# Norm phases unrolled over 16 sequences with four buffers, and another order of work on POOL

**Profile.** One profiled execution on the slowest core, in us unless ns is written; L12 is line 12 of the kernel. 1 busy time (PEld: TensorE's weight loads), 2 busy tenths in 40 slices (PEclk: granted clock), 3 DMA queues, 4 the chain that ended last, 5 costly groups with the idle time before them and its releaser, 6 DMA issues. The chain is left out here.

```text
span 4730.9 us, 87894 instructions
## 1 busy us (share of the span) xinstructions
PE 4016.5 (85%) x22303; PEld 2893.6 (61%) x22304; DVE 3552.4 (75%) x11793; ACT 2941.9 (62%) x6060; POOL 1479.9 (31%) x1533
## 2 busy tenths in 40 slices
PE   8999419539999999999999469999999899999892
PEld 6887406415555555555555258888875688888761
DVE  7887314448888888888888468888877788888774
ACT  2222104239999998989999247777763577777640
POOL 2222350243434434343444322222221222222113
PEclk9999559869999999999999679999999899999995
DMA  0000121110000000000000000000000000000001
GB/s 28 9 9 6 41 99 48 42 29 0 8 2 5 7 0 7 2 5 7 0 5 0 0 20 0 0 0 0 0 9 0 5 0 0 0 0 0 0 0 36
DMA packets 62129, 51.08 MB, mean 11 GB/s; under 512 B 8749, under 2 KB 54738, under 8 KB 61778
## 3 DMA queue, kind: packets, MB, share of 16 engines
q1 hardware_dynamic: 57938, 41.75, 2.8%
q0 software_dynamic: 4096, 8.40, 0.6%
HBM read 32.29 MB, written 17.83 MB: 11 GB/s over the span
## 5 line engine op out<-in xcount | busy, mean ns | idle before, releaser
L293 PE MATMUL bank<-a_hid,a_w_f 128*128 128x512 f32 x1024 | 481.3, 592 | 0.0
L887 ACT ACTIVATE l_pb<-l_sm,l_nmx 128x192 f32<-128x192 f32 (+1 forms) x1024 | 439.2, 433 | 16.0 <-DVE l_nmx L995 16.0
L350 ACT ACTIVATE a_hid<-bank,a_cols 128x512 f32<-128x512 f32 x512 | 350.4, 688 | 101.1 <-PE bank L46 98.0
L401 DVE TENSOR_SCALAR a_xn<-bank,a_mv,a_rstd 128x128 f32<-128x128 f32 x1024 | 349.7, 404 | 60.2 <-POOL a_rstd L482 51.6
L767 PE MATMUL bank<-l_vt,l_pt 128*128 128x64 f32 x2048 | 363.7, 270 | 21.1 <-ACT l_pt L897 21.1
L1135 POOL TENSOR_SCALAR l_ss<-l_ss 128x16 f32<-128x16 f32 x128 | 32.4, 253 | 1114.6 <-DVE l_ss L1025 1114.6
L1137 POOL TENSOR_TENSOR l_rs<-l_ss,l_mhalf 128x16 f32<-128x16 f32 x128 | 375.3, 2932 | 10.7
L480 POOL TENSOR_SCALAR a_ve<-a_mv 128x4 f32<-128x4 f32 x256 | 58.7, 229 | 936.4 <-DVE a_mv L75 925.8
L897 ACT COPY l_pt<-bank 128x512 f32<-128x512 f32 (+1 forms) x512 | 273.1, 533 | 75.5 <-PE bank L743 73.6
L767 PEld LDWEIGHTS bank<-l_vt,l_pt 128*128 128x128 f32 x2048 | 299.1, 191 | 27.9 <-ACT l_pt L897 25.4
L991 DVE CUSTOM_DVE_ANT_0 l_sm<-bank,l_band 128x192 f32<-128x192 f32 (+1 forms) x1024 | 286.8, 336 | 25.2 <-PE bank L752 16.8
(11 more groups left out here) (277 smaller groups left out, 11328.8 us busy)
## 6 DMA issues: line engine op xcount, KB each, us to landing
x_sorted<-nr_zeros SPq DMA_DIRECT2D x8, 576.0 KB, 5.3
ex_xin<-x_sorted SPq DMA_DIRECT2D x72, 64.0 KB, 1.8
y_sorted<-ex_yo SPq DMA_DIRECT2D x72, 64.0 KB, 1.5
l_xt<-in_L_attn_hidden_states SPq DMA_DIRECT2D x64, 64.0 KB, 1.7
a_w_f<-in_L_attn_Wf SPq DMA_DIRECT2D x16, 256.0 KB, 2.7
out_x<-n_xn SPq DMA_DIRECT2D x16, 256.0 KB, 2.2
ex_w<-in_L_ffn_W SPq DMA_DIRECT2D x8, 256.0 KB, 4.6
ex_b<-in_L_ffn_b SPq DMA_DIRECT2D x1, 2048.0 KB, 17.6
```

Source lines behind the costliest of these rows:

```text
L293: mm = pe.matmul(bank[:, F, :], w_f2[:, f, :], hid[:, f, :], start=(f == 0), stop=(f == FT - 1))
L350: act.activation(hid[:, f, :], bank[:, H + f % 2, :], ACT.Gelu_apprx_tanh, bias=col_f1(in_block[FF], f)).then_inc(h_done, 1)
L401: last = dve.tensor_scalar(dst[:, c, :], tiles(src)[:, c, :], mv[:, i, c, 0:1], rstd[:, i, c:c + 1], ALU.subtract, ALU.mult)
L887: a = act.activation(pb[:, (c + lag) % 2, h, L_WIN + lo:], sm[:, h, lo:], ACT.Exp, bias=nmx[:, h:h + 1], accum_out=psum[:, (c + lag) % 2, ...
```

**Starting point.**

| what | value |
|---|---|
| time, median of 3 runs | 4730.67 us (4729.82 to 4736.4) |
| span of the profiled execution | 4730.9 us |
| routing norm, first and last power start | 484.6 and 581.2 us |
| second outer norm, first add | 2645.4 us |
| last norm, first and last power start | 4638.12 and 4724.33 us |
| granted TensorE clock in the three norm phases | 0.50 |
| 500 to 540 us (40 us, routing norm) busy: PE, DVE, ACT, POOL | 21.67, 15.46, 7.74, 15.04 us |
| 4680 to 4727 us (47 us, last norm) busy: PE, DVE, ACT, POOL | 8.89, 21.78, 0.00, 19.45 us |
| whole span busy: PE, DVE, ACT, POOL | 85%, 75%, 62%, 31% |

**Task.**

```python
x = _layernorm(x + _L0_attn_ref(x, ...), axis=-1)
x = _layernorm(x + _L0_ffn_ref(x, ...), axis=-1)
x = _layernorm(x + _L1_attn_ref(x, ...), axis=-1)
x = _layernorm(x + _L1_ffn_ref(x, ...), axis=-1)
```

**Change tried.** The three phases become straight-line code over the 16 sequences, with four buffers of `y`, `st`, `mv`, `ve`, `rstd` and `xn` and four PSUM banks for the sums. In step s POOL adds sequence s and then waits for the variance of sequence s-1 and takes its power. TensorE transposes back sequence s-2 in step s instead of s-1. In the routing norm VectorE writes the normalised tile to `xw` itself, so ScalarE's copy from `xn` to `xw` and the `tok_done` semaphore are gone, and TensorE does the router product of sequence s-3 ahead of the transposes back of s-2. The increments of the semaphore `passed` go as well. What is computed stays the same.

```diff
@@ -1554,13 +1556,13 @@
         return phase_semaphore(nc, g, tag + name)
 
     x_all, xw, ident, bank = g.x, g.xw, g.ident, g.bank
-    y = sb("y", [P, 2, T])
-    st = sb("st", [P, 2, C, 6])
-    mv = sb("mv", [P, 2, C, 2])
-    ve = sb("ve", [P, C])
+    y = sb("y", [P, NB, T])
+    st = sb("st", [P, NB, C, 6])
+    mv = sb("mv", [P, NB, C, 2])
+    ve = sb("ve", [P, NB, C])
     mhalf = sb("mhalf", [P, C])
-    rstd = sb("rstd", [P, 2, C])
-    xn = sb("xn", [P, 2, C, D])
+    rstd = sb("rstd", [P, NB, C])
+    xn = sb("xn", [P, NB, C, D])
     mh_done = sem("mh_done")
     y_done = sem("y_done")
     y_mm = sem("y_mm")
...
-    out1 = sem("out1")
-    out_done = [out0, out1]
-    Y, BACK = (0, 1), (2, 3)
+    out_done = [sem("out%d" % k) for k in range(NB)]
+    Y, BACK = (0, 1, 2, 3), (4, 5, 6, 7)
     block = ctx.enter_context(nc.Block())
-
-    def there(i, c, lag):
-        return not isinstance(i, int) or 0 <= 2 * i + c - lag < B
 
     @block.tensor
     def _(pe):
-        def step(i, c):
-            n = 2 * i + c
-            p, q = c % 2, (c - 1) % 2
-            if there(i, c, 0):
-                pe.wait_ge(y_done, n + 1)
-                pe.wait_ge(xn_done, n + (START - 1))
+        for s in range(B + 2):
+            if s < B:
+                pe.wait_ge(y_done, s + 1)
+                if s >= NB:
+                    pe.wait_ge(xn_done, s - NB + 1)
                 for k in range(C):
-                    mm = pe.transpose(bank[:, Y[p], k * P:(k + 1) * P], y[:, p, k * P:(k + 1) * P], ident[:, :])
+                    mm = pe.transpose(bank[:, Y[s % NB], k * P:(k + 1) * P], y[:, s % NB, k * P:(k + 1) * P], ident[:, :])
                 mm.then_inc(y_mm, 1)
-            if there(i, c, 1) and out is None:
-                pe.wait_ge(xn_done, n + START)
-                pe.wait_ge(x_done, n + (START - 2))
-                pe.wait_ge(xw_done, n + (START - 2))
+            if s >= 2 and out is None:
+                n = s - 2
+                pe.wait_ge(xn_done, n + 1)
+                if n >= NB:
+                    pe.wait_ge(x_done, n - NB + 1)
+                    pe.wait_ge(xw_done, n - NB + 1)
                 for k in range(C):
-                    mm = pe.transpose(bank[:, BACK[q], k * P:(k + 1) * P], xn[:, q, k, :], ident[:, :])
+                    mm = pe.transpose(bank[:, BACK[n % NB], k * P:(k + 1) * P], xn[:, n % NB, k, :], ident[:, :])
                 mm.then_inc(back_mm, 1)
-
-        pair_loop(pe, step, 1)
 
     @block.gpsimd
     def _(pool):
         pool.wait_ge(mh_done, 1)
-
-        def step(i, c):
-            n = 2 * i + c
-            p = c % 2
-            if there(i, c, 0):
-                if not (isinstance(i, int) and n < 2):
-                    pool.wait_ge(y_mm, n - 1)
-                pool.tensor_tensor(y[:, p, :], x_all[:, n, :], xw[:, n, :], ALU.add).then_inc(y_done, 1)
+        for s in range(B + 1):
+            if s < B:
+                if s >= NB:
+                    pool.wait_ge(y_mm, s - NB + 1)
+                pool.tensor_tensor(y[:, s % NB, :], x_all[:, s, :], xw[:, s, :], ALU.add).then_inc(y_done, 1)
+            if s >= 1:
+                n = s - 1
                 pool.wait_ge(mv_done, n + 1)
-                pool.wait_ge(xn_done, n + (START - 1))
-                apart(pool, g)
-                pool.tensor_scalar(ve[:, :], mv[:, p, :, 1], EPS_OUT, None, ALU.add).then_inc(ve_done, 1)
+                if n >= NB:
+                    pool.wait_ge(xn_done, n - NB + 1)
+                pool.tensor_scalar(ve[:, n % NB, :], mv[:, n % NB, :, 1], EPS_OUT, None, ALU.add).then_inc(ve_done, 1)
                 pool.wait_ge(ve_done, n + 1)
-                pool.tensor_tensor(rstd[:, p, :], ve[:, :], mhalf[:, :], ALU.pow).then_inc(rstd_done, 1)
-
-        pair_loop(pool, step, 1)
+                pool.tensor_tensor(rstd[:, n % NB, :], ve[:, n % NB, :], mhalf[:, :], ALU.pow).then_inc(rstd_done, 1)
 
     @block.vector
     def _(dve):
-        dve.sem_inc(xn_done, START)
         dve.memset(mhalf[:, :], -0.5).then_inc(mh_done, 1)
-
-        def step(i, c):
-            n = 2 * i + c
-            p, q = c % 2, (c - 1) % 2
-            if there(i, c, 0):
-                dve.wait_ge(y_mm, n + 1)
-                if not (isinstance(i, int) and n < 2):
-                    dve.wait_ge(ve_done, n - 1)
-                apart(dve, g)
-                layer_stats(dve, g, bank[:, Y[p], :].rearrange("p (c d) -> p c d", c=C), st[:, p], mv[:, p], bn_done, n + 1, mv_done)
-            if there(i, c, 1):
-                dve.wait_ge(rstd_done, n)
-                if out is None:
-                    if not (isinstance(i, int) and n < 3):
-                        dve.wait_ge(back_mm, n - 2)
-                elif not (isinstance(i, int) and n < 3):
-                    k = (c - 1) % 2
-                    dve.wait_ge(out_done[k], (2 * i + c - 1 - k) * 8)
+        for s in range(B + 1):
+            if s < B:
+                p = s % NB
+                dve.wait_ge(y_mm, s + 1)
+                if s >= NB:
+                    dve.wait_ge(ve_done, s - NB + 1)
+                layer_stats(dve, g, bank[:, Y[p], :].rearrange("p (c d) -> p c d", c=C), st[:, p], mv[:, p], bn_done, s + 1, mv_done)
+            if s >= 1:
+                n = s - 1
+                q = n % NB
+                dve.wait_ge(rstd_done, n + 1)
+                if n >= NB:
+                    if out is None:
+                        dve.wait_ge(back_mm, n - NB + 1)
+                    else:
+                        dve.wait_ge(out_done[q], (n // NB) * 16)
                 for k in range(C):
                     x = dve.tensor_scalar(xn[:, q, k, :], bank[:, Y[q], k * P:(k + 1) * P], mv[:, q, k, 0:1], rstd[:, q, k:k + 1], ALU.subtract, ALU.mult)
                 x.then_inc(xn_done, 1)
 
-        pair_loop(dve, step, 1)
-
...
@@ -1764,31 +1735,32 @@
     @block.tensor
     def _(pe):
         pe.wait_ge(c_in, 5 * 16)
-
-        def step(i, c):
-            n = 2 * i + c
-            p, q = c % 2, (c - 1) % 2
-            if there(i, c, 0):
-                pe.wait_ge(y_done, n + 1)
-                pe.wait_ge(xn_done, n + (START - 1))
+        for s in range(B + 3):
+            if s < B:
+                pe.wait_ge(y_done, s + 1)
+                if s >= NB:
+                    pe.wait_ge(xn_done, s - NB + 1)
                 for k in range(C):
-                    mm = pe.transpose(bank[:, Y[p], k * P:(k + 1) * P], y[:, p, k * P:(k + 1) * P], ident[:, :])
+                    mm = pe.transpose(bank[:, Y[s % NB], k * P:(k + 1) * P], y[:, s % NB, k * P:(k + 1) * P], ident[:, :])
                 mm.then_inc(y_mm, 1)
-            if there(i, c, 1):
-                pe.wait_ge(xn_done, n + START)
-                pe.wait_ge(xT_done, n + (START - 2))
+            if 0 <= s - 3 < B:
+                n = s - 3
+                pe.wait_ge(xT_done, n + 1)
+                if n >= NT:
+                    pe.wait_ge(lg_done, n - NT + 1)
                 for k in range(C):
-                    mm = pe.transpose(bank[:, BACK[q], k * P:(k + 1) * P], xn[:, q, k * P:(k + 1) * P], ident[:, :])
+                    mm = pe.matmul(bank[:, LG[n % NT], k * E_COUNT:(k + 1) * E_COUNT], xT[:, n % NT, k * P:(k + 1) * P], wr[:, :], start=True, stop=True)
+                mm.then_inc(lg_mm, 1)
+            if 0 <= s - 2 < B:
+                n = s - 2
+                pe.wait_ge(xn_done, n + 1)
+                if n >= NT:
+                    pe.wait_ge(xT_done, n - NT + 1)
+                for k in range(C):
+                    mm = pe.transpose(bank[:, BACK[n % NT], k * P:(k + 1) * P], xw[:, n, k * P:(k + 1) * P], ident[:, :])
                 mm.then_inc(back_mm, 1)
-            if there(i, c, 2):
-                pe.wait_ge(xT_done, n + (START - 1))
-                pe.wait_ge(lg_done, n + (START - 3))
-                for k in range(C):
-                    mm = pe.matmul(bank[:, LG[p], k * E_COUNT:(k + 1) * E_COUNT], xT[:, p, k * P:(k + 1) * P], wr[:, :], start=True, stop=True)
-                mm.then_inc(lg_mm, 1)
-
-        pair_loop(pe, step, 2)
-
+
+        pe.wait_ge(lg_done, B)
         pe.wait_ge(oh_done, 1)
         pe.matmul(bank[:, 6, :], before[:, :], key[:, :, :], start=True, stop=True)
         pe.matmul(bank[:, 7, :], ones[:, :], key[:, :, :], start=True, stop=True).then_inc(cnt_mm, 1)
...
     @block.scalar
     def _(act):
-        for x in (tok_done, xT_done, lg_done):
-            act.sem_inc(x, START)
         nc.scalar.preload_act_table_set("exp_and_others")
-
-        def step(i, c):
-            n = 2 * i + c
-            p, q = c % 2, (c - 1) % 2
-            if there(i, c, 1):
-                act.wait_ge(back_mm, n)
-                if not (isinstance(i, int) and n < 3):
-                    act.wait_ge(lg_mm, n - 2)
-                act.copy(xT[:, q, :], bank[:, BACK[q], :]).then_inc(xT_done, 1)
-                apart(act, g)
-                act.copy(xw[:, n - 1, :], xn[:, q, :]).then_inc(tok_done, 1)
```

(152 more changed lines are left out.)

**Estimate beforehand.** The prediction took latency chains in three norm stages as the bound, with TensorE binding the routing norm after the change. 4730.7 - 41 - 41 (outer norms) - 39 (routing norm) = 4610 us; forecast 4612 us, range 4597 to 4637.

**Outcome.** Run time went down by 2.8%.

The kernel after takes 4598.12 us (4595.71 to 4601.09, 4 runs) against 4730.24 us, a ratio of 0.9717 (95% interval 0.9704 to 0.9731): 132 us less. That is 14 us less than the forecast of 4612 us and at the very low edge of the range, which began at 4597: the median lies 1 us above it, and the ratio 0.9717 of the 4730.67 us that the forecast started from gives 4596.8 us.

What follows compares the result with a forecast made beforehand.

Steps and rivals of the forecast that it cites:

- each norm was a latency chain and not bound by an engine: In the three norm stages: a latency chain of 16 sequences; in the last norm POOL works 2.6 of 5.8 us.
- the trip from an add to the end of its power would be spread over two sequences: In the norms: 4.3 to 4.5 us plus 1.3, shared by two sequences, at least 2.9 us each.
- The term of 3.0 us a sequence in the two outer norms: Second outer and last norm: 3.0 us a sequence instead of 5.74, over 15 periods, saving 41 us each.
- at least 2.9 us: Lower limit for a sequence in the norms, from the add-to-power trip spread over two sequences.
- a small loss in straight-line code: Unrolled norm code, or in-order engine waits of some 0.1 us a sequence: a small loss more likely than a gain.
- the rival of the prediction, starvation by unrolled code: Unrolled norms: engines starved of instructions over 2.7 us a sequence, ending slower at about 4745 us; chance of slower 0.02.
- TensorE would bind the routing norm: Routing norm: three TensorE groups, 3.57 us, with gaps 3.85 us a sequence against 6.44, saving 39 us.
- the drain: End of the routing norm: last sequences and the router's tail stay as they are, no change.
- ScalarE's copy from `xn` to `xw` was off the path: Routing norm: the ScalarE copy that the change removes is off the path; no saving counted.
- the granted clock might rise in the denser stage, for 8 us: Routing norm, TensorE: a clock rising from 0.50 would give some 8 us; not counted in the sum.
- the rest of the kernel stays as it is: Outside the overlapped periods: first and last sequences, the zero fill and the router's tail stay unchanged.

**Why the prediction had the mechanism right and its sizes wrong.**

**Main cause.** The measured gain, 132 us, comes from sequences that overlap in the three norm phases where they ran one by one. The order on POOL is the key: with it alone put back to add, wait, power, the changed kernel took 4703.9 us, 106 us more than with it, and a sequence 5.30 us instead of 2.65. (These kernels and the changed one ran in different comparisons, with 4735.2 and 4730.2 us before; by the ratios, 0.9935 and 0.9717, the step is 103 us, and everything in the change but this order is worth 31 us.) It does not stand alone. The same order in the old loop, with two buffers, gave 4687.4 us, so 48 us of the 132 (4735.2 us before in the same comparison). With two buffers instead of four the changed kernel took 4639.8 us, and with TensorE transposing back one step earlier 4640.7 us (some 42 us more each, 39 by the ratios). No run kept the hardware loop with everything else changed, so what the unrolling is worth by itself stays open. The parts are not to be added up: POOL's order lets the next sum start, the banks let TensorE take it before VectorE has left the last but one, and the later transposes back keep TensorE from standing at a normalisation meanwhile.

**That each norm was a latency chain and not bound by an engine: right.** Before, POOL worked 2.6 of 5.8 us a sequence. By the starts of the powers a sequence took 6.44, 5.68 and 5.75 us in the three phases before and takes 3.31, 2.66 and 2.65 us after, and the kernel's end came 132 us sooner.

**That the trip from an add to the end of its power would be spread over two sequences: right, and it is the bound.** After the change the trip is 3.97 us to the epsilon add plus 1.32, and half of 5.29 is 2.65 us, the period measured. With two increments of the semaphore `passed` put back (one on VectorE ahead of the statistics, one on POOL ahead of the epsilon add) the trip to the epsilon add was 4.24 us; the formula gives 2.78 us, and 2.77 and 2.79 were measured. Both engines' own work lies close below: without a wait POOL starts a new add after 2.57 us (4574.95 to 4577.52) and VectorE new statistics after 2.58 us (4577.42 to 4580.00), so a shorter trip would gain at most 0.1 us a sequence.

**The trip's size: the step that failed.** The term of 3.0 us a sequence in the two outer norms was too long: 2.65 us was measured, which is 5 us more saved in each of them. The prediction carried the trip of before, 4.3 to 4.5 us, into the new code and got "at least 2.9 us" (4.3 + 1.3 gives 2.8), went to 3.0 for waits that did not come, and held a small loss in straight-line code for more likely than a gain. But bookkeeping between the operations was part of that trip, and it got shorter. The steps, before (loop) and after, both in the last norm:

| step | before | after |
|---|---|---|
| add to transposes | 4713.85 to 4715.25: 1.40 us | 4574.95 to 4576.26: 1.31 us |
| transposes to statistics | to 4716.60: 1.35 us | to 4577.42: 1.16 us |
| statistics to aggregation | to 4717.63: 1.03 us | to 4578.45: 1.03 us |
| aggregation to epsilon add | to 4718.32: 0.69 us | to 4578.92: 0.47 us |
| sum | 4.47 us | 3.97 us |

The operations themselves are as long as before (the add 1.26 us in both, the statistics 0.89); only the time between them shrank. Putting the two increments back alone brings 0.27 us of it back. The profile of before held a clue: its first two sequences, which are straight-line code with these increments, have a trip of 4.22 us (4633.59 to 4637.81), as the changed kernel has with them (4.24), and only those in the loop have 4.36 us and more. Taken from there, the period would have been 2.77 us. The remaining 0.2 us thus goes with the loop, which is argued from those rows and was not tested by itself. The two outer norms saved 45.5 and 46.7 us where 41 each were forecast.

The Trainium skill's page "Runtime: NRT & Kernel Launch", section "Instruction fetch mechanics", says that instructions are fetched ahead in order, mostly hidden, while a taken branch to a page that is not there yet stalls the engine. The rows agree with the first half: the rival of the prediction, starvation by unrolled code for more than 2.7 us a sequence, did not come. VectorE stands once in each of the three unrolled phases for nothing that the profile shows, for 0.18 to 0.24 us. The extra code shows as 87 packets of the instruction queue q14 instead of 76, and 31 of q8 instead of 19. What a branch cost in the old loop no run here shows.

**That TensorE would bind the routing norm: right, and mis-sized.** The prediction took the three groups' 3.57 us and added gaps, 3.85 us. Measured were 3.50 us with no gap at all, TensorE busy for 35.00 of the 35.00 us from 500 to 535 us. The start of the phase runs faster than that, while the pipeline fills, so that the 15 periods by the powers average 3.31 us; the drain took some back, 10.6 us from the last power to the router's tail (535.6 to 546.2) against 7.9 before (581.2 to 589.0), a term the prediction had at zero. Net 44 us saved where 39 were forecast.

**That ScalarE's copy from `xn` to `xw` was off the path: as far as the trace of before shows.** VectorE, which had to wait for that copy before it normalised into the same buffer, stood 0.4 us there in the whole phase, and that for POOL's power. No run put the copy back by itself.

**That the granted clock might rise in the denser stage, for 8 us: it did not.** It stayed at 0.50.

**That the rest of the kernel stays as it is: within the scatter.** The traces of before and after differ by 4.5 us outside the three phases, while the traces of the four variants of the changed kernel lie 3 to 6 us lower there than that of the changed kernel itself. The three phases alone saved 136 us.

**What to carry to other kernels.**

When an engine works at both ends of a chain that another item could share, put its work on the next item ahead of its wait for the last one; then look at every engine that runs in order, and at every buffer, for the next place where two stages still take turns. Here each of three such places, left in alone (the old order on POOL, two buffers, the earlier transposes back), cost between about 40 and 105 us of 132. A new period is worked out as the trip divided by the number of items in flight, next to the busy time of each engine; and the trip is to be taken from code of the form that the new kernel will have (here the straight-line first iterations of the old one, less the increments that go), since loop and semaphore bookkeeping between short operations made up 0.5 of 4.5 us: 0.27 us the two increments, the rest, by the rows, the loop.

**What the runs showed of the hardware that was not expected.**

- TensorE's granted clock stayed at 0.50, that is 1.2 GHz, through the whole routing norm, although the engine was busy for 35.00 of 35.00 us between 500 and 535 us with float32 transposes and eight-column products. It had been at 1.00 from 460 to 470 us, where the engine was busy for 8.59 of 10 us, and fell between 470 and 478 us, where it was busy for 1.86 of 8 us. The durations bear the reading out: a 128x128 transpose took 422 ns here (median) and 273 ns in the later attention sublayer, where the clock was at 1.00 for the most part.

```profile
460.00:470.00 10.00, 8.59 (x56) 6.62 (x54) 6.04 (x13) 1.79 (x7) 1.83 (x2) 1.00 0.00 1
470.00:478.00 8.00, 1.86 (x6) 1.17 (x6) 0.85 (x2) 0.69 (x2) 1.83 (x2) 0.66 0.00 1
478.00:490.00 12.00, 3.68 (x16) 3.14 (x16) 4.52 (x25) 1.28 (x1) 7.68 (x9) 0.50 0.72 273
490.00:510.00 20.00, 19.42 (x91) 18.05 (x89) 15.18 (x74) 3.96 (x11) 15.78 (x19) 0.50 0.20 80
510.00:535.00 25.00, 25.00 (x116) 23.45 (x116) 18.14 (x88) 4.72 (x14) 16.27 (x20) 0.50 0.00 1
```

  The Trainium skill's page "TensorE: Matmul & The Clock Gate", Part 1, says that the array's clock is throttled by default and that activity releases it. These rows differ: being busy in the profile was not enough for a release in this mix, and a kernel's plan should not count on it.
- An increment of a semaphore that an engine does by itself between its wait and its next operation is not free on a chain: two of them cost 0.27 us a trip, 0.11 to 0.14 us a sequence with two sequences in flight (2.77 and 2.79 us against 2.66 and 2.65).
- POOL's adds and VectorE's statistics and normalisations now run at the same time and did not slow one another in the outer norms: the add has a median of 1262 ns in both kernels, the normalisation of 401 ns a tile.
